# Transformer layer on 8 cores: half of the h chunks of six groups as seven products of half blocks, squares of h in pairs

## The edit

Groups 0 and 1 keep the plain chunks. In groups 2 to 7 the 32 chunks are taken as four quads of eight: four chunks plain, the other four (two hidden-unit chunks of the first half of h and two of the second) through seven products of half blocks (half the inner dimension, 256 tokens each). The weight sums for this (`S1`, `S2`, `S4`, and one written over a block of w1) are made by VectorE during group 1, the four sums of token blocks (`T1` to `T4`) in each product stage. Partial products are joined by four adds or copies of VectorE between PSUM banks and one copy of ScalarE to SBUF in each quad. The GELU of a joined chunk reads two half banks.

In all groups the square now takes two chunks (1024 columns) into `sqb`, which is one buffer of that size, and GpSimd adds 1024 columns at once to `accq`, which is one buffer too; `statistics` adds its two halves. The buffers `accs` and `accq` are no longer alternated by group, and the running sum of h uses another PSUM bank from group 1 on.

```diff
@@ GpSimd
-                for m in range(32):
-                    k = 32 * g + m
+                for m in range(16):
+                    k = 16 * g + m
                     gp.wait_ge(sqd.h, k + 1)
-                    a = accq[:, (g % 2) * 512:(g % 2 + 1) * 512]
-                    b = sqb[:, (m % 2) * 512:(m % 2 + 1) * 512]
+                    a = accq[:, :]
+                    b = sqb[:, :]
...
@@ ScalarE
             def square(k):
-                m = k % 32
-                sc.wait_ge(gld.h, k + 1)
-                if k >= 2:
-                    sc.wait_ge(aqd.h, k - 1)
-                sqd.inc(sc.activation(out=sqb[:, (m % 2) * 512:(m % 2 + 1) * 512],
-                                      in_=h4r[:, (m % 4) * 512:(m % 4 + 1) * 512],
+                sc.wait_ge(gld.h, 2 * k + 2)
+                if k >= 1:
+                    sc.wait_ge(aqd.h, k)
+                sqd.inc(sc.activation(out=sqb[:, :],
+                                      in_=h4r[:, (k % 2) * 1024:(k % 2 + 1) * 1024],
                                       func=AF.Square))
             def gelu(k):
...
+                if g >= WG and i in (2, 3):
+                    sc.wait_ge(y1d.h, k - i + 4)
+                    hr = hr.rearrange("p (s t) -> p s t", s=2)
+                    src = both(BS, BT, i - 2)
+                elif g >= WG and i in (5, 6):
+                    sc.wait_ge(y1d.h, k - i + 7)
+                    sc.wait_ge(wps.h, 4 * (4 * (g - WG) + n // 8) + 4)
+                    hr = hr.rearrange("p (s t) -> p s t", s=2)
+                    src = both(BU, BV, i - 5)
+                else:
+                    sc.wait_ge(y1d.h, k + 1)
                 if k >= 4:
                     sc.wait_ge(asd.h, k - 3)
+                    sc.wait_ge(sqd.h, k // 2 - 1)
...
+            def pass_c(Q):
+                sc.wait_ge(wpd.h, 4 * Q + 2)
+                if Q >= 1:
+                    sc.wait_ge(wps.h, 4 * Q)
+                wcs.inc(sc.activation(out=w5[:, :], in_=bank(BW), func=AF.Identity,
+                                      bias=cst[:, 2:3]))
@@
             for g in range(NG):
                 for m in range(32):
                     k = 32 * g + m
+                    if g >= WG and m % 8 == 0:
+                        pass_c(4 * (g - WG) + m // 8)
                     if k >= 2:
                         gelu(k)
-                    if m >= 1:
-                        square(k - 1)
+                    if m >= 2 and m % 2 == 0:
+                        square(k // 2 - 1)
...
-                square(32 * g + 31)
+                square(16 * g + 15)
@@ TensorE
+            def w_product(g, q, p):
+                Q = 4 * (g - WG) + q
+                if p == 1:
+                    if q == 0:
+                        te.wait_ge(zad.h, 4 * g + 4)
+                        te.wait_ge(y2r.h, rd_of(g - 1, 7, 0))
+                    else:
+                        te.wait_ge(gld.h, 32 * g + 8 * q - 4)
...
+                elif p in (2, 6):
+                    te.wait_ge(wps.h, 4 * Q + 1)
+                elif p in (7, 3):
+                    te.wait_ge(wps.h, 4 * Q + 2)
+                else:
+                    te.wait_ge(wps.h, 4 * Q + 3)
...
+                for j in range(2):
+                    for c in range(4):
+                        lhsT, rhs = wfactors(p, q, j, c)
+                        mm = te.matmul(out=bank(wbank[p])[:, j * 256:(j + 1) * 256],
+                                       lhsT=lhsT, rhs=rhs,
+                                       start=(p in (1, 5) and j == 0 and c == 0),
+                                       stop=(j == 1 and c == 3), skip_group_check=True)
+                    if p in (3, 4):
+                        y1d.inc(mm)
+                if p in (1, 5, 6, 7):
+                    wpd.inc(mm)
+
+            def superquad(g, q):
+                w_product(g, q, 1)
+                w_product(g, q, 5)
+                w_plain(g, q, 0)
+                w_product(g, q, 2)
+                w_product(g, q, 6)
+                w_plain(g, q, 1)
+                w_product(g, q, 7)
+                w_product(g, q, 3)
+                w_plain(g, q, 2)
+                w_product(g, q, 4)
+                w_plain(g, q, 3)
@@ VectorE
+            def z_sums():
+                tsd.inc(dv.tensor_tensor(out=T1, in0=B12, in1=B11, op=ALU.subtract))
+                dv.drain()
+                tsd.inc(dv.tensor_tensor(out=T2, in0=B22, in1=T1, op=ALU.subtract))
+                tsd.inc(dv.tensor_tensor(out=T3, in0=B22, in1=B12, op=ALU.subtract))
+                dv.drain()
+                tsd.inc(dv.tensor_tensor(out=T4, in0=B21, in1=T2, op=ALU.subtract))
+
+            def pass_a(Q):
+                if Q % 4:
+                    dv.wait_ge(gld.h, 32 * (Q // 4 + WG) + 8 * (Q % 4) - 1)
+                dv.wait_ge(wpd.h, 4 * Q + 1)
+                wps.inc(dv.tensor_copy(out=bank(BV), in_=bank(BS)))
+
+            def pass_b(Q):
+                dv.wait_ge(wpd.h, 4 * Q + 3)
+                dv.wait_ge(wcs.h, Q + 1)
+                wps.inc(dv.tensor_tensor(out=bank(BT), in0=bank(BV), in1=w5[:, :],
+                                         op=ALU.add))
+
+            def passes_de(Q):
+                dv.wait_ge(wpd.h, 4 * Q + 4)
+                wps.inc(dv.tensor_copy(out=bank(BU), in_=bank(BV)))
+                wps.inc(dv.tensor_tensor(out=bank(BV), in0=bank(BV), in1=w5[:, :],
+                                         op=ALU.add))
+
+            def superquad(g, q):
+                Q, n = 4 * (g - WG) + q, 8 * q
+                pass_a(Q)
+                if q > 0:
+                    h4_chunk(g, n - 2)
+                    h4_chunk(g, n - 1)
+                pass_b(Q)
+                h4_chunk(g, n)
+                h4_chunk(g, n + 1)
+                passes_de(Q)
+                for i in range(2, 6):
+                    h4_chunk(g, n + i)
```

More of the change, by code:

```diff
@@ L35 @@
 NFIRST = 4
+WG = 2
 class Sem:
@@ L84, in build_program @@
     s1t = sb("s1t", [128, 16 * 256], BF16)
+    with nc.sbuf_tensor("s12w", [128, 2 * 4096], FP8) as s12w:
+        pass
     sb("pad_z1", [128, 16 * 256], BF16)
@@ L161, in build_program @@
     sbC("pad_w1q2", [128, 8 * H], FP8)
+    esT = ExitStack()
+    esT.enter_context(nc.sbuf_tensor("pad_b12", [128, 16384], FP8))
+    tz12 = esT.enter_context(nc.sbuf_tensor("tz12", [128, 2 * 1024], BF16))
+    s4w = esT.enter_context(nc.sbuf_tensor("s4w", [128, 4096], FP8))
+    esT.close()
     sbC("pad_w2q", [128, 32 * D], FP8)
@@ L164, in build_program @@
     x2r = sbC("x2r", [128, 4 * D], F32)
+    with nc.sbuf_tensor("tz34", [128, 2 * 1024], BF16) as tz34:
+        pass
     rowsb = sbC("rowsb", [128, D], F32)
-    accs = sbC("accs", [128, 2 * 512], F32)
-    accq = sbC("accq", [128, 2 * 512], F32)
+    accs = sbC("accs", [128, 512], F32)
+    accq = sbC("accq", [128, 1024], F32)
+    w5 = sbC("w5", [128, 512], F32)
     h4r = sbC("h4r", [128, 4 * 512], BF16)
@@ L192, in build_program @@
     qps = [q0ps, q1ps, q2ps]
+    with nc.psum_tensor("pall", [128, 8 * 512], F32) as pall:
+        pass
     p3 = ExitStack()
@@ L204, in build_program, with bank, both @@
     y1p = [y1p0, y1p1]
+    def bank(b):
+        return pall[:, b * 512:(b + 1) * 512]
+    BS, BT, BU, BV, BW = 3, 4, 5, 6, 7
+    def both(b0, b1, j):
+        v = pall[:, :].rearrange("p (b s t) -> p b s t", b=8, s=2)
+        return v[:, b0:b1 + 1:b1 - b0, j]
     def S(name):
@@ L238, in build_program @@
     td = S("td"); ssd = S("ssd"); y2r = S("y2r")
+    wpd = S("wpd"); wps = S("wps"); wcs = S("wcs"); tsd = S("tsd"); wsm = S("wsm")
     xb2 = S("xb2"); csm = S("csm"); rwd = S("rwd"); bcm = S("bcm"); cbd = S("cbd")
@@ L443, in pbank, with chunk_of, wchunk, wfactors @@
         if p in (1, 6, 7):
-            return y2p[0][:, u * 512:(u + 1) * 512]
+            return bank((BS, BW)[u])
         if p in (5, 3):
-            return y2p[1][:, u * 512:(u + 1) * 512]
-        return y1p1[:, :] if u else y2x[:, :]
+            return bank((BT, BU)[u])
+        return bank((BV, 2)[u])
+    def chunk_of(g, n):
+        if g < WG:
+            return n
+        q, i = n // 8, n % 8
+        return 4 * q + (2, 3, 0, 1, 18, 16, 17, 19)[i]
+    def wchunk(c, m):
+        return w1q[:, c * H + m * 128:c * H + (m + 1) * 128]
+    w1v = w1q[:, :].rearrange("p (c h q r) -> p c h q r", c=8, h=2, q=4)
+    A11, A12, A21, A22 = (w1v[:, c0:c0 + 4, h, :, 0:256]
+                          for h in range(2) for c0 in (0, 4))
+    S1, S2, S4 = (a.rearrange("p (c q r) -> p c q r", c=4, q=4)
+                  for a in (s12w[:, 0:4096], s12w[:, 4096:8192], s4w[:, :]))
+    z3 = z1T[:, 2 * 4096:3 * 4096].rearrange("p (c t) -> p c t", c=8)
+    B11, B12, B21, B22 = (z3[:, c0:c0 + 4, t0:t0 + 256]
+                          for c0 in (0, 4) for t0 in (0, 256))
+    T1, T2, T3, T4 = (a.rearrange("p (c t) -> p c t", c=4)
+                      for a in (tz12[:, 0:1024], tz12[:, 1024:2048],
+                                tz34[:, 0:1024], tz34[:, 1024:2048]))
```

(165 more changed lines are left out.)

## The computation

```python
def _L0_attn_ref(x, Wqkv, bqkv, Wout, bout):        # x: (8, 4096, 1024)
    q, k, v = jnp.split(jnp.einsum('btd,de->bte', x, Wqkv) + bqkv, 3, axis=-1)
    q = q / norm(q); k = k / norm(k)                # over the last axis
    kv = jnp.sum(k * v, axis=-2, keepdims=True)     # over the tokens
    return jnp.einsum('btd,de->bte', q * kv, Wout) + bout

def _L0_ffn_ref(x, ln1_g, ln1_b, w1, b1, ln2_g, ln2_b, w2, b2):   # w1: (4096, 1024)
    h = layer_norm(x, ln1_g, ln1_b)
    h = jnp.einsum('bsd,hd->bsh', h, ternary_quant(w1)) + b1
    h = jax.nn.gelu(h, approximate=False)
    h = layer_norm(h, ln2_g, ln2_b)
    return jnp.einsum('bsh,dh->bsd', h, ternary_quant(w2)) + b2

x = x + attn(layernorm(x));  x = x + ffn(layernorm(x))
```

## The kernel as it stood

| | |
|---|---|
| time, median of 3 | 1365.85 us (1365.64 to 1366.73) |
| profiled execution, its own time | 1365.35 us |
| span in its profile, slowest core | 1363.8 us (cores 1359.2 to 1363.8) |
| TensorE matmul (PE) busy | 1340.1 us, 98% |
| VectorE (DVE) busy | 950.5 us, 70% |
| ScalarE (ACT) busy | 815.9 us, 60% |
| GpSimd (POOL) busy | 589.9 us, 43% |
| chain that ended last | PE 90%, of it the h chunks (L1139) 31% |
| granted clock of TensorE | 0.997 to 1.0 on all cores |

### Profiler output for the unedited kernel

One profiled execution on the slowest core, in us unless ns is written; L12 is line 12 of the kernel. 1 busy time (PEld: TensorE's weight loads), 2 busy tenths in 40 slices (PEclk: granted clock), 3 DMA queues, 4 the chain that ended last, 5 costly groups with the idle time before them and its releaser, 6 DMA issues.

```text
span 1363.8 us, 22680 instructions; the slowest of 8 cores (1359.2 to 1363.8 us)
## 1 busy us (share of the span) xinstructions
PE 1340.1 (98%) x6780; PEld 619.6 (45%) x6780; DVE 950.5 (70%) x1416; ACT 815.9 (60%) x1371; POOL 589.9 (43%) x417
## 2 busy tenths in 40 slices
PE   6999999999999999999999999999999999999998
PEld 2444444444444444444444444444444444444443
DVE  2887898868778888994674575575575566566566
ACT  2577887566677786526744754763753762762740
POOL 2233334476666655904704703712721730740740
PEclk9999999999999999999999999999999999999999
DMA  9998879858789951121004014004003003112101
GB/s 186 249 270 257 293 231 262 201 153 267 267 278 291 288 174 63 32 90 65 27 6 155 1 31 155 2 32 155 1 32 123 32 32 108 47 32 79 46 1 62
DMA packets 56282, 173.14 MB, mean 127 GB/s; under 512 B 6497, under 2 KB 6625, under 8 KB 56161
## 3 DMA queue, kind: packets, MB, share of 16 engines
q1 hardware_dynamic: 28512, 103.43, 22.6%
q10 hardware_dynamic: 23042, 59.88, 14.7%
q0 software_dynamic: 4608, 8.39, 4.1%
HBM read 146.51 MB, written 33.55 MB: 132 GB/s over the span
## 4 chain that ended last, share of the span: by engine, by line
PE 90%; DMA 3%; ACT 2%; DVE 1%; issue 1%; ACTq 1%; DVEq 1%
PE y1p L1139 31%; PE y2p L1168 18%; PE kvps L942 11%; PE patt L1091 8%; PE y2p L1198 4%; PE y1p L1168 4%; PE y2x L1168 4%; PE q1ps L1024 3%; PE q0ps L1024 3%; PE q2ps L1024 2%; DMA wst<-w1t 2%; PE zt L1059 1%; PE tps L933 1%; ACT jk L680 1%; PE patt L1024 1%
## 5 line engine op out<-in xcount | busy, mean ns | idle before, releaser
L1139 PE MATMUL y1p<-z1T,w1q 128*128 128x512 bf16 x2048 | 443.7, 379 | 0.0
L627 POOL TENSOR_TENSOR accq<-accq,sqb 128x512 f32<-128x512 f32 x248 | 330.6, 1333 | 122.3 <-ACT sqb L875 118.7
L884 ACT ACTIVATE h4r<-y1p,cols_sb,mc 128x512 bf16<-128x512 f32 x256 | 199.8, 780 | 229.6 <-PE y1p L1139 224.1
L1139 PEld LDWEIGHTS y1p<-z1T,w1q 128*128 128x128 fp8e4 x2048 | 200.3, 98 | 242.2 <-issue 1.0
L942 PE MATMUL kvps<-wkv,z1T 128*128 128x512 bf16 x1024 | 230.6, 383 | 4.3 <-DVE z1T L1277 2.3
L1488 DVE TENSOR_SCALAR h4T<-h4r,cols_sb 128x512 bf16<-128x512 bf16 x256 | 105.0, 410 | 183.1 <-ACT h4r L884 183.0
L1503 DVE TENSOR_TENSOR y2x<-y2x,h4r 128x512 f32<-128x512 f32 x237 | 164.1, 692 | 0.5
L875 ACT ACTIVATE sqb<-h4r 128x512 f32<-128x512 bf16 x256 | 158.0, 620 | 0.2 <-POOL accq L627 0.2
L624 POOL COPY accq<-sqb 128x512 f32<-128x512 f32 x8 | 5.0, 626 | 351.9 <-ACT sqb L875 351.9
L942 PEld LDWEIGHTS kvps<-wkv,z1T 128*128 128x128 bf16 x1024 | 99.4, 99 | 122.7 <-issue 11.9
L553 POOL TENSOR_TENSOR acc<-acc,vb 128x1024 f32<-128x1024 f32 x31 | 73.2, 2360 | 176.6 <-DVE vb L1306 172.6
(11 more groups left out here) (171 smaller groups left out, 1727.7 us busy)
## 6 DMA issues: line engine op xcount, KB each, us to landing
xr<-x SPq DMA_DIRECT2D x62, 512.0 KB, 6.7
wst<-w2t ACTq DMA_DIRECT2D x32, 512.0 KB, 6.1
hold_z<-x2scr SPq DMA_DIRECT2D x32, 512.0 KB, 4.6
x2r<-x2scr SPq DMA_DIRECT2D x32, 512.0 KB, 4.2
out<-x2r SPq DMA_DIRECT2D x32, 512.0 KB, 4.7
x2scr<-xr SPq DMA_DIRECT2D x30, 512.0 KB, 5.6
wst<-w1t ACTq DMA_DIRECT2D x26, 512.0 KB, 6.9
hold_z<-w2t ACTq DMA_DIRECT2D x40, 256.0 KB, 6.5
```

Source lines behind the costliest of these rows:

```text
L627: aqd.inc(gp.tensor_tensor(out=a, in0=a, in1=b, op=ALU.add))
L884: gld.inc(sc.activation(out=h4r[:, (m % 4) * 512:(m % 4 + 1) * 512], in_=y1p[m % 2][:, :], func=AF.Gelu, scale=mc[:, 0:1], bias=cols[:, C_ ...
L1139: mm = te.matmul(out=y1p[m % 2][:, :], lhsT=w1q[:, c * H + m * 128:c * H + (m + 1) * 128], rhs=zmoving(ZT, c), start=(c == 0), stop=(c == 7))
```

## Measured

New time over old: 1.0713, so slower.

The changed kernel takes 1463.77 us (median of 4, 1463.02 to 1465.2) against 1366.29 us: a ratio of 1.0713, 95% interval 1.0694 to 1.0732. It is 97.5 us slower, where 22 us slower was forecast, outside the range.

The account below looks back on a forecast made before the run. TensorE was taken as the limit, until the squares' single buffer closed a 3.7 us loop. Its 22 us over six groups replace the 20.8 us gain, and groups 0 and 1 add 1 to 2: 1388 us, range 1368 to 1398.

Parts of the forecast that it names:

- The direction: Whole kernel: slower than before, chance 0.80; faster 0.15, within 0.2% 0.05.
- The loop: Single squares buffer: square waits for previous add, add for square; about 3.7 us a pair, above TensorE's 3.25 and 3.46.
- 1.1 us at the end of each group: VectorE at a changed group's end: scaling and sum of the last chunk, 1.1 us before the next stage's second product.
- TensorE's work and the gain: Quads of h: four of eight chunks as seven half products instead of eight, removing 20.8 us over 24 quads.
- that case: Squares and products of h: wide add under 1.9 us, TensorE stays the limit, 1347 us; chance of faster 0.15.
- The loop's price: Six changed groups: next stage's second product at 66 instead of 62.3 us, +3.7 us each, 22 us replacing the gain.
- Everything else fits behind it: Chunks of h: all other work hides behind TensorE's products, 1.73 us a chunk and 55.4 us a group.
- Groups 0 and 1: Plain chunks with wide squares, a pair every 3.46 us on TensorE: these groups add 1 to 2 us.

## Looking back

### Why the prediction was wrong

**The main cause.** VectorE's scaling of h, a bf16 operation from SBUF to SBUF, stands still while GpSimd runs its add of squares. The change made that add 2.35 us long (1.26 before), and it also put joins on VectorE (copies and adds of partial products) that TensorE waits for. The scaling's mean rose from 410 to 993 ns, 149 us over 256 of them; a scaling started 0.18 us after an add ended 0.16 us after the add's end, and one with GpSimd idle took 0.34 us. With the squares in two buffers, leaving the scalings out took the kernel from 1449.8 to 1349.7 us, 100 us. That leaves out their own work too, but most of the 100 us is the hold: with the scalings in place and the adds back at 512 columns, in two buffers, the kernel took 1363.2 us, only 13.5 us more than without them.

The second cause is the single buffer of the squares: it alone, without scalings, costs 62 us (1411.4 against 1349.7 us; the run with two buffers also rounds the squares to bf16, and an add of those takes 2.13 us instead of 2.35). Together the two cost 114 us, less than their sum; the likely reason, not tested, is that both delay the same chain. Against that stands a gain of 16.3 us, and 114 less 16 is the measured 97.5.

The Trainium skill, in "SBUF — State Buffer", section "Who interferes with whom", says that a VectorE instruction in a mode that uses two ports, which a `tensor_scalar` can enter when its operands meet the conditions, contends with GpSimd: whoever issues first has the shared pair of ports for its whole instruction, and the other fully blocks. By that rule a scaling behind an add waits for the rest of the add, and the trace agrees: 2.33 us beside an add of 2.35, 0.34 alone. The same section says that a VectorE instruction with two SBUF inputs contends with a GpSimd instruction that reads SBUF, and the trace agrees: the scaling written as a scalar_tensor_tensor took 2.83 us behind an add and 0.74 free. The running sums of h with one input in PSUM took 0.68 to 0.70 us throughout.

**The direction.** Slower was forecast and slower it was. The loop that the forecast named would have been enough for that: with the scalings left out and the loop kept, the kernel was 45 us over the kernel before. But the other 52 us of the loss came with the scalings, for which the forecast had nothing but 1.1 us at the end of each group.

**TensorE's work and the gain: right in the main.** The forecast was 20.8 us less work from seven products for eight, to come through if nothing else held TensorE, and it named 1347 us for that case. With both causes taken away the kernel took 1349.7 us, 16.3 us less than before. A group shrank from 106.07 to 103.2 us, 2.9 us where the 20.8 us meant 3.5; 0.2 of the gap are the added products for the statistics (16 in 0.62 us where 8 took 0.40). The kernel before without scalings was not run, so a part of the 16.3 us may be theirs.

**The loop: right in mechanism and in its period.** The forecast read a closed loop of square, hop to GpSimd, wide add and hop back off the new waits, about 3.7 us a pair. Measured: 3.70 us, with a square of 1.06 us, hops of 0.20 and 0.10 us and an add of 2.34 us. The terms that the forecast took add up to 3.75 us, with the hop back 0.1 us too long.

**The loop's price: mis-sized.** The forecast gave it +41 us, from 1347 to 1388 us. With scalings left out, so that only the loop was left, the kernel took 1411.4 us, +62 us. A group grew to 113.3 us, 7.2 us over the old length where 3.7 was forecast. The forecast ended its sum where the second product of the next stage could start, at 66 us. In one group of that run (842.80 to 910.54 us in its timeline) it started 67.7 us in, 1.7 us later, behind TensorE's wait of 4.80 us for the next group's tokens. The forecast also left out what followed that wait, a lower granted clock (0.72 from 910.8 to 917 us): 16 matmuls took 5.44 us instead of 3.6, another 1.8 us. The two are about the 3.5 us a group that the forecast lacked.

**"Everything else fits behind it": the step that failed.** The forecast counted VectorE as 1.1 us at the end of a group, from durations read where GpSimd adds 512 columns, and gave the four joins of each quad (eight chunks of h) no time at all. In the changed kernel VectorE was busy 14.8 of 15 us from 900 to 915 us. A join that TensorE needed stood behind a held scaling, and TensorE waited 2.41 us and then ran at a mean clock of 0.63 for 4.6 us. TensorE waited for this first join 18 times, 29.2 us in all, and over the run, by an estimate from a mean granted clock of 0.978 (0.998 before), some 32 us of full-speed time were not granted, after 3 us before. With the scalings left out and the one buffer kept, the kernel took 52 us less.

**Groups 0 and 1: mis-sized too.** The forecast gave these groups 1 to 2 us. From the last transposes of group 0 to those of group 1 it took 108.5 us instead of 92.3, 16 us more. There VectorE also makes twelve weight sums, in three sets of four. The means of the sets were 2.0 to 2.2 us, and with the scalings left out each sum took 1.215 us. One set in the changed kernel, and the same with scalings left out (min/median/max in ns):

```profile
L1657 DVE TENSOR_TENSOR s12w<-w1q 128x1024 fp8e4<-128x1024 fp8e4 x4 | 8.9, 2230 | 0.0
...
L1655 DVE TENSOR_TENSOR s12w<-w1q x4: 1212/1215/1215, 630.4 to 641.2; 128x1024 fp8e4<-128x1024 fp8e4 x4
```

Without scalings and with two buffers that stretch took 92.5 us: there the weight sums cost TensorE nothing. Group 0, which makes no weight sums, took 128.7 us instead of 122.4, and 123.4 with the scalings left out.

**The two parts of the change were not additive.** The wide squares alone on the kernel before cost 25 us (1392.0 us), as VectorE still had 74.6 us of idle time for GELUs in which held scalings could catch up. The half-block products alone gained 3 us (1363.2 us). Together they cost 97 us, and only 34.5 us of that idle time were left. The likely reason, argued and not tested by itself, is that one part took the slack that the other part's waits had needed.

### What to carry to other kernels

Before an operation is moved, widened or merged on GpSimd, look at what VectorE does from SBUF to SBUF at the same time: here such an operation, started behind a GpSimd add, lasted until the add's end, so a wide add could cost VectorE up to its whole length. Add up each in-order engine's work per period with those holds and with every new step in it, not only the engine that was the limit before. And a merged operation with a single buffer is a closed loop; its period has to be below the period of the limiting engine before anything else is worth counting.

### What was not expected of the hardware

- A scaling that began 0.57 us behind an add ended 0.15 us after it, and the next add, already due, began only 0.16 us after the last one's end: the two engines took turns. With adds back to back, the scalings were held one after the other (1.70, 1.76 and 1.75 us in a row), and more buffering for GpSimd's input brought only 14 us.
- The hold goes both ways: an add that began 0.28 us after a free two-input operation of VectorE took 2.66 us instead of 2.35.
- After a wait of 2.41 us TensorE's granted clock was 0.63 over the next 4.6 us, and after one of 1.88 us at 899 us in the same group it was 1.00.
